# The transformer's preparation inside the first mixture, and unread TensorE products in the waits of router and rank counts

## The chip, the cores and the metric

The kernel runs on one core of a Trainium2 chip. The metric is the device time of one execution in microseconds (us). A core has five engines that run their own instruction streams and meet only in semaphores: TensorE (PE in the profile: matrix products and transposes, results in PSUM), VectorE (DVE), ScalarE (ACT), GpSimd (POOL), and SyncE (SP), which here only issues DMA transfers. The profile also gives the clock that was granted to TensorE, as a share of full speed; two levels occur, 0.50 (1.2 GHz) and 1.00 (2.4 GHz).

## The reference

The input is x of 4 batches, 512 positions and 128 channels, with a conditioning vector `cond` per batch (4×128), a context `ctx` (4×154×128) and two masks. Four blocks follow one another, each as a residual:

```
x = x + slot_attention(cond, ctx, layernorm(x))
x = x + shared_mixture(layernorm(x))        # top-1 of 7 experts, plus one shared expert for all
x = x + transformer(layernorm(x), cond, ctx, masks)
x = x + choice_mixture(layernorm(x))        # each expert takes its best rows

# inside the transformer, for each of 6 layers and each of 3 norms (self, cross, feed-forward)
gb = cond @ w.T + b;  g, be = split(gb, 2)
xn = ln(x) * (1 + g) + be
```

So the transformer needs, before its first layer: the normalized x (called h), the 18 pairs of gains and offsets (`ada`), the context with channels on the partitions (`ctx_t`), the rope tables, and each mask as a row in memory. All of these but h depend on inputs alone.

## The kernel before

x stays in SBUF as `main_x`, 128 partitions by 16 tiles of 128 rows. `program` (L2289) calls four stages in order, and each stage (and the router within a mixture) is a block of its own: an engine enters the next block when every engine has left this one. Where the trace shows an unconditional branch, an engine goes from one block to the next.

`route` (L1513) is called by both mixtures. VectorE takes the layer norm's statistics, GpSimd the root, VectorE the normalized tiles; TensorE transposes 16 tiles (L1566) and forms 16 products with the router's weights (L1571, logits, 8 columns wide); VectorE and ScalarE make the softmax. A float32 product or transpose of this kernel shows as up to two passes on TensorE (x32 for 16 products).

`shared_moe` (L1629) first chooses an expert per row on VectorE (L1903 to L1911), then counts on TensorE, by products with a triangle of ones and with ones (L1782, L1786), how many rows of each expert precede a row; VectorE makes target rows from the counts (L1917 to L1942; the last instructions release `PLACED`). From there two things run side by side. GpSimd scatters the rows, sorted by expert, into memory (L1754, 16 indirect DMAs), and SP loads them back in slots of 128 (L1741). TensorE meanwhile works the shared expert for the first half of the batches (`dense(FIRST)`, L1795 and L1804). Then come 22 slots of routed rows, each with its expert's weights; then `dense(REST)`, while GpSimd gathers each row's result (L1770, 16 indirect DMAs); last VectorE adds weight times gathered row to x (L1975). The order on every engine is the order of the code. VectorE writes all constants itself at the start (L1882 to L1893), and SP issues all weight loads inside this block, so that TensorE waits for the shared expert's weights before the counts.

`transformer` (L732) starts with `prepare` (L1396), a block of its own. SP loads the inputs; TensorE transposes `cond` and `ctx` and forms 36 products of 4 columns (L1467, 72 passes) of the norm weights with `cond`; VectorE takes the layer norm of x (L1474, L1478, root on GpSimd L1434, L1492) and adds bias and 1 to the products (L1498, L1503). Then the transformer's own block begins. Its pieces run in one hand-written plan in 28 steps (two batches overlap by steps), and every engine walks through the same plan. At its start GpSimd sets the ones rows of `k_hat[0]`, `v_aug` and `cv`; VectorE sets `o_ps` and the ones rows of `q_hat[0]` (ROWS_FIRST), walks through the first step (statistics A L1291, apply A L1302, rope L1311), and then sets the other ones rows (ROWS_LATER). SP writes query and key rows to memory and loads them back into `q_hat` and `k_hat`; the scores' maxima follow on TensorE (L1124) and VectorE (L1328).

Of the kernel before, what the change touches and what calls it, by code (L numbers as in the profile page):

```python
# [21 lines left out]
P = 128  # L22
# [709 lines left out]
def transformer(nc, x_sb, ident, passed, ins):  # L732
    with ExitStack() as ctx:
# [3 lines left out]
        h = sb("h", [P, TILES, D])  # L737
        ctx_t = sb("ctx_t", [P, BATCH, CK])
        ada = sb("ada", [P, LAYERS, 3, 2, BATCH])
        rope = sb("rope", [P, 4, SEQ])  # L740
        mask_d = nc.dram_tensor("tf_mask_rows", [BATCH, SEQ], BF16, kind="Internal").ap()
        cmask_d = nc.dram_tensor("tf_cmask_rows", [BATCH, CK], BF16, kind="Internal").ap()
        prepare(nc, x_sb, ident, ins, h, ctx_t, ada, rope, mask_d, cmask_d)


# [63 lines left out]
        w_a_loaded, w_c_loaded, w_e_loaded = sem("w_a_loaded"), sem("w_c_loaded"), sem("w_e_loaded")  # L809

# [37 lines left out]

        def c0(st, thread):

            return st.batch(thread) * QT
# [4 lines left out]
        def _(pool):  # L856
            set_ones(nc.gpsimd, k_hat[0]).then_inc(setup_done, 1)
            pool.wait_ge(setup_done, 1)
            nc.gpsimd.memset(v_aug[:, :, :, :, :], 1.0).then_inc(setup_done, 1)
            nc.gpsimd.memset(cv0[:, :, :], 1.0).then_inc(setup_done, 1)  # L860
            nc.gpsimd.memset(cv1[:, :, :], 1.0).then_inc(setup_done, 1)
            nc.gpsimd.memset(minus_half[:, :], -0.5).then_inc(setup_done, 1)
            pool.wait_ge(setup_done, CONSTANTS)

            def rstd_of(st, piece):
# [7 lines left out]
                    .then_inc(rstd_done[t], 1)  # L873

            def cut(n):
# [3 lines left out]
                def run(st, piece):  # L879
# [13 lines left out]
                    nc.gpsimd.tensor_tensor(p[:, 2, :], rest[:, 0:w], p[:, 1, :], ALU.subtract).then_inc(step, 1)  # L893
                return run
# [119 lines left out]
        def _(pe):  # L1014
# [48 lines left out]
            def values(st, piece, l_ps):  # L1063
                wait_l_read(pe, st, ("A", "lnT", 0))
# [127 lines left out]
            pe.wait_ge(setup_done, CONSTANTS)  # L1192
# [17 lines left out]
        def _(act):  # L1210
# [52 lines left out]
            act.wait_ge(setup_done, CONSTANTS)  # L1263
# [6 lines left out]
        def _(dve):  # L1270
# [27 lines left out]
            def ln_apply(st, piece):  # L1298
# [5 lines left out]
                last.then_inc(xh_done[t], 1)  # L1304

# [64 lines left out]
            for t in ROWS_FIRST:  # L1370
                set_ones(nc.vector, t).then_inc(rows_set, 1)
# [11 lines left out]
            def step(st):  # L1383
                work(st)
                if st.l is None and st.s0 == -2:
# [10 lines left out]
def prepare(nc, x_sb, ident, ins, h, ctx_t, ada, rope, mask_d, cmask_d):  # L1396

    with ExitStack() as ctx:
        mem = Memory(nc, ctx, "prep")
        sb, ps, sem = mem.sb, mem.ps, mem.sem  # L1400
        n_w = sb("n_w", [P, LAYERS * 3, 2 * D])
        n_b = sb("n_b", [P, LAYERS * 3 * 2])
        emb = sb("emb", [BATCH, D])
        emb_t = sb("emb_t", [P, BATCH])
        c_sb = sb("c_sb", [P, BATCH, 2, D])
        m8 = sb("m8", [BATCH, SEQ], U8)
        cm8 = sb("cm8", [BATCH, CTX], U8)
        mrow = sb("mrow", [BATCH, SEQ], BF16)
        cmrow = sb("cmrow", [BATCH, CK], BF16)
        stats = sb("stats", [P, TILES, 6])  # L1410
        mv = sb("mv", [P, TILES, 2])
        var_eps = sb("var_eps", [P, TILES])
        rstd = sb("rstd", [P, TILES])
        minus_half = sb("minus_half", [P, TILES])
        ct_ps = [ps(f"ct_ps{i}", [P, 2, P]) for i in range(2)]
        e_ps = ps("e_ps", [P, BATCH])
# [7 lines left out]
        with nc.Block() as block:  # L1424
# [47 lines left out]
            def _(dve):  # L1472
# [31 lines left out]
                dve.wait_ge(step, 5)  # L1504

EXPERTS = 8  # L1510
# [809 lines left out]
```

## Time and profile before

| what | value |
|---|---|
| time, three runs | 2980.86, 2991.83 (median), 3001.18 us |
| the profiled execution's own time | 2986.04 us |
| its span on the core | 2984.2 us |
| mean granted TensorE clock | 0.934 |
| busy: PE, DVE, ACT, POOL | 2637.3, 2065.9, 1659.0, 676.1 us |

| stage | from | to (us) |
|---|---|---|
| slot attention | 0 | 196.2 |
| router of the first mixture | 196.2 | 214.9 |
| choice, counts, target rows | 215.2 | 231.0 |
| dense first half beside the scatter | 231.0 | 255.2 |
| 22 slots | 255.8 | 333 |
| dense rest beside the gather, then the sums | 333 | 362.2 |
| preparation | 362.2 | 390.2 |
| transformer | 390.3 | 2827 |
| second router and mixture | 2827 | 2984 |

A row of a timeline gives the start, the duration, the engine, the line, what is written and read, and in brackets how long the engine had been idle and what ended that. Repeated instructions are joined in one row with their count.

### The profile page before, as it was taken

To read this page: it belongs to the slowest core of one execution; us is meant where nothing else is said; L and a number is where in the kernel's file an instruction comes from. 1 tells how busy PE (TensorE), PEld (TensorE's weight loads), DVE (VectorE), ACT (ScalarE), POOL (GpSimd) and SP (SyncE) were. 2 spreads that over 40 slices of the span, in tenths; PEclk is the share of its full clock that TensorE was granted. 3 is DMA by queue.
4 is the path that set the end of the run, shared out by engine and by line. 5 is a ranking of instruction groups with operands and counts; after the bars stand their busy time and mean duration, and the time that the engine had idled before them with its cause. 6 is when DMAs were issued, how large, how long until landed. Compare 5 with 4: busy or idle time off the path is not lost. (4 is left out here: it accounts for less than half of the span.)

```text
span 2984.2 us, 56173 instructions
## 1 busy us (share of the span) xinstructions
PE 2637.3 (88%) x15462; PEld 1198.3 (40%) x15463; DVE 2065.9 (69%) x5181; ACT 1659.0 (56%) x2916; POOL 676.1 (23%) x903
## 2 busy tenths in 40 slices
PE   5659747799999999999999999999999999997698
PEld 3345521234433444333443434434344343432276
DVE  7763446678777877778777787777877778752345
ACT  4642202456666666666666666666666666663244
POOL 4532221212122222212222122221212212111000
PEclk9979856899999999999999999999999999997689
DMA  0013221121222212212122121221212222111000
GB/s 34 1 32 107 76 70 43 48 68 43 64 73 54 78 39 69 73 52 76 40 72 73 50 74 42 73 70 53 65 51 73 59 64 63 48 30 29 11 11 25
DMA packets 82610, 162.12 MB, mean 54 GB/s; under 512 B 28374, under 2 KB 69170, under 8 KB 76754
## 3 DMA queue, kind: packets, MB, share of 16 engines
q1 hardware_dynamic: 81298, 156.49, 18.9%
q8 instruction: 144, 2.36, 0.3%
q0 software_dynamic: 1024, 2.10, 0.2%
q14 instruction: 144, 1.18, 0.1%
HBM read 119.95 MB, written 36.25 MB: 52 GB/s over the span
## 5 line engine op out<-in xcount | busy, mean ns | idle before, releaser
L1241 ACT ACTIVATE tf_probs<-tf_s_ps 128x512 f32<-128x512 f32 x2016 | 1122.8, 595 | 675.5 <-PE tf_s_ps L1152 438.7
L1328 DVE TENSOR_REDUCE tf_neg_maxM<-tf_m_ps 128x1 f32<-128x512 f32 x1536 | 966.9, 682 | 282.7 <-PE tf_m_ps L1124 279.7
L1152 PE MATMUL tf_s_ps<-tf_q_hat,tf_k_hat 76*128 76x512 bf16 x1536 | 530.2, 390 | 90.4 <-DMA tf_q_hat<-tf_max_partsM 50.3
L1124 PE MATMUL tf_m_ps<-tf_k_hat,tf_q_hat 73*128 73x512 bf16 x1536 | 510.6, 395 | 35.8 <-DMA tf_k_hat<-tf_mask_rows 26.2
L1178 PE MATMUL tf_o_ps<-tf_probs,tf_v_aug 128*9 128x512 f32 x3072 | 399.4, 598 | 0.4 <-ACT tf_probs L1241 0.2
L1336 DVE TENSOR_REDUCE tf_neg_maxC<-tf_m_ps 128x3 f32<-128x480 f32 (+2 forms) x552 | 311.0, 615 | 32.8 <-PE tf_m_ps L1135 31.4
L1152 PEld LDWEIGHTS tf_s_ps<-tf_q_hat,tf_k_hat 76*128 76x128 bf16 x1536 | 142.2, 98 | 443.1 <-ACT tf_probs L1241 266.0
L1124 PEld LDWEIGHTS tf_m_ps<-tf_k_hat,tf_q_hat 73*128 73x128 bf16 x1536 | 143.5, 98 | 335.4 <-DVE tf_neg_maxM L1328 195.7
L883 POOL TENSOR_TENSOR tf_roped<-tf_own,tf_partner 128x512 f32<-128x512 f32 (+1 forms) x96 | 103.8, 1081 | 400.5 <-DVE tf_partner L1311 400.5
L1135 PE MATMUL tf_m_ps<-tf_ck_hat,tf_cq_hat 73*128 73x160 bf16 x1536 | 179.6, 239 | 11.9 <-DMA tf_cq_hat<-tf_cq_rows 4.3
L1135 PEld LDWEIGHTS tf_m_ps<-tf_ck_hat,tf_cq_hat 73*128 73x128 bf16 x1536 | 118.6, 99 | 143.3 <-DVE tf_neg_maxC L1336 63.6
L1253 ACT ACTIVATE tf_o_sb<-tf_o_ps 128x512 f32<-128x512 f32 x192 | 115.2, 600 | 107.8 <-PE tf_o_ps L1188 87.0
L869 POOL TENSOR_SCALAR tf_var_epsC<-tf_mvC 128x4 f32<-128x4 f32 x24 | 5.5, 228 | 745.8 <-DVE tf_mvC L1295 745.8
L1363 DVE RECIPROCAL tf_denom<-tf_l_ps 128x16 f32<-128x16 f32 x192 | 48.2, 251 | 130.2 <-PE tf_l_ps L1095 129.1
L1156 PE MATMUL tf_s_ps<-tf_cq_hat,tf_ck_hat 76*128 76x512 bf16 x384 | 130.5, 389 | 7.9 <-DMA tf_cq_hat<-tf_max_partsC 6.1
L1280 DVE TENSOR_TENSOR tf_h<-tf_l_ps,tf_h 128x512 f32<-128x512 f32 x72 | 49.6, 689 | 119.7 <-PE tf_l_ps L1109 86.1
L869 POOL TENSOR_SCALAR tf_var_epsA<-tf_mvA 128x4 f32<-128x4 f32 x24 | 5.5, 228 | 521.4 <-DVE tf_mvA L1295 521.4
L1095 PE MATMUL tf_l_ps<-main_ident,tf_o_sb 128*128 128x128 f32 x768 | 114.8, 277 | 2.6 <-ACT tf_o_sb L1253 2.6
L1101 PE MATMUL tf_l_ps<-tf_xn_tE,tf_w_e 128*128 128x512 f32 x192 | 107.8, 649 | 2.3 <-ACT tf_xn_tE L1216 2.3
L1060 PE MATMUL tf_l_ps<-tf_xn_tA,tf_w_a 128*128 128x512 f32 x192 | 104.3, 629 | 1.3 <-ACT tf_xn_tA L1216 1.0
L1184 PE MATMUL tf_o_ps<-tf_probs,tf_cv 128*9 128x512 f32 x768 | 102.1, 604 | 0.2
L1188 PE MATMUL tf_o_ps<-tf_probs,tf_cv 32*9 32x512 f32 x768 | 101.6, 599 | 0.0
(349 smaller groups left out, 3498.7 us busy)
## 6 DMA issues: line engine op xcount, KB each, us to landing
tf_q_hat<-tf_q_rows SPq DMA_DIRECT2D x24, 1152.0 KB
tf_k_hat<-tf_k_rows SPq DMA_DIRECT2D x72, 384.0 KB
tf_cq_hat<-tf_cq_rows SPq DMA_DIRECT2D x24, 1152.0 KB
tf_q_rows<-tf_parts_q SPq DMA_DIRECT2D x24, 384.0 KB, 2.6
tf_k_rows<-tf_parts_k SPq DMA_DIRECT2D x24, 384.0 KB, 2.5
tf_cq_rows<-tf_parts_cq SPq DMA_DIRECT2D x24, 384.0 KB, 2.5
tf_ck_hat<-tf_ck_rows SPq DMA_DIRECT2D x72, 120.0 KB
moe_w_in<-in_m_in_dram SPq DMA_DIRECT2D x8, 512.0 KB, 6.9
```

Of the source, the lines that this page charges most:

```text
L1060: return mm(l_ps[:, :], w[:, n, :], xn_t[piece[0]][:, :], start=True, stop=True)
L1095: last = tr(l_ps[:, q * P:(q + 1) * P], o_sb[g % 2][:, q * P:(q + 1) * P], ident[:, :])
L1101: return mm(l_ps[:, :], w_e[:, 1 + n, :], xn_t["E"][:, :], start=True, stop=True)
L1124: mm(m_banks[st.bank_of("M", piece)][:, :], q_hat[b][0:ROWS_MAX, head, q * P:(q + 1) * P], k_hat[b][0:ROWS_MAX, head, :], start=True, stop ...
L1135: last = mm(m_banks[st.bank_of("M", piece)][:, c:c + CK], cq_hat[0:ROWS_MAX, head, q * P:(q + 1) * P], ck_hat[0:ROWS_MAX, head, :], start= ...
L1152: last = mm(out[:, :], k_hat[b][0:ROWS_ALL, head, kt * P:(kt + 1) * P], q_hat[b][0:ROWS_ALL, head, :], start=True, stop=True)
L1156: last = mm(out[:, :], ck_hat[0:ROWS_ALL, head, 0:P], cq_hat[0:ROWS_ALL, head, :], start=True, stop=True)
L1178: last = mm(o_ps[32 * j:32 * j + HD + 1, :], v_aug[:, b, kt, 4 * g + j, :], probs[(4 * m + j) % PROBS][:, :], start=(kt == 0), stop=(kt == 3),
L1241: nc.scalar.activation(probs[c % PROBS][:, :], s_banks[st.bank_of("S", piece)][:, :], ACT.Exp)\
L1253: nc.scalar.activation(o_sb[i % 2][:, :], o_ps[:, :], ACT.Copy).then_inc(o_copied, 1)
L1328: nc.vector.tensor_reduce(neg_max["M"][:, piece[2]:piece[2] + 1], m_banks[st.bank_of("M", piece)][:, :], AX.X, ALU.max, negate=True).then_ ...
L1336: nc.vector.tensor_reduce(neg_max["C"][:, f:f + w], m_banks[st.bank_of("M", piece)][:, 0:w * CK].rearrange("p (f k) -> p f k", f=w), AX.X, ...
```

## The change

`prepare` is taken out. `ctx_t` and `cond_t` come transposed from the host (a change of layout of the inputs). Its tiles live in an object `Start`, made ahead of the first mixture. Its work goes to five places:

- loads: `route` issues, behind its own weights, eight loads that `shared_moe` hands it (`preload`): the triangle, `cond_t`, norm weights and biases, masks, and the shared expert's weights. The context and the rope tables are loaded behind the routed experts.
- mask rows: VectorE makes them once the target rows are placed.
- adaptive-norm products: TensorE does 8 of the 36 behind the first dense half (`ada_products(0)`) and 28 behind the last (`ada_products(1)`), into a free part of a PSUM bank. VectorE adds bias and 1 at the end of the mixture.
- sums and statistics: VectorE adds the gathered rows batch by batch, each batch with a semaphore of its own, and takes each batch's statistics at once, between and behind the last dense batches. GpSimd takes the root of the first four tiles behind its last gather.
- h: four tiles at the end of the mixture; the other twelve, and the statistics of the last four tiles, in the transformer's first step ahead of ROWS_LATER.

In the transformer the ones rows of `q_hat[0]` are set behind the first apply, GpSimd's set-up stands behind its first root, and TensorE waits for it only at `values`. In the mixture, VectorE's constants but `rank` go to GpSimd. Last, `keep_clock` puts products of 128×512 whose result nobody reads on TensorE: two at the start of each router and one behind its logits, one at the start of the first mixture's block and three behind the counts.

```diff
 def route(...):
+                keep_clock(2)
                 for b in range(BATCH):
 ...
                 last.then_inc(logits_ready, 1)
+                keep_clock(1)
 def shared_moe(...):
+        def preload(sp):
+            sp.dma_start(before[:, :], ins["m1_before"]).then_inc(loaded_before, 16)
+            sp.dma_start(emb_t[:, :], ins["cond_t"]).then_inc(loaded_n, 16)
 ...
+            sp.dma_start(n_w[:, :, :], ins["n_w"]).then_inc(loaded_n, 16)
+            sp.dma_start(w_in[:, SHARED, :, :], ins["m0_in"][SHARED]).then_inc(loaded_shared, 16)
 ...
+                def ada_products(part):
+                    for a in range(*ADA_PARTS[part]):
+                        last = mm(ada_out[:, a * BATCH:(a + 1) * BATCH], n_w[:, a // 2, a % 2 * D:(a % 2 + 1) * D],
+                                  emb_t[:, :], start=True, stop=True)
+                    last.then_inc(ada_ready, 1)
+                def keep_clock(times):
+                    for _ in range(times):
+                        mm(xt_bank[:, :], ident[:, :], x_t[:, 0:SEQ], start=True, stop=True)
+                keep_clock(1)
+                pe.wait_ge(loaded_before, 16)
 ...
                 last.then_inc(ranked, 1)
+                keep_clock(3)
+                pe.wait_ge(loaded_shared, 32)
 ...
+                ada_products(0)
+                pe.wait_ge(loaded, 32 * NULL)
                 turn_x(0, 0)
                 slots_in_step(step, 2, 2 + FULL)(pe)
                 dense(REST, up, down)
+                ada_products(1)
 ...
-                v.memset(zeros[:, :], 0.0).then_inc(choice, 1)
-                v.memset(ones[:, :], 1.0).then_inc(choice, 1)
 def transformer(...), VectorE:
+                if t == "A" and first_step(st):
+                    for rows in ROWS_FIRST:
+                        set_ones(nc.vector, rows).then_inc(rows_set, 1)
 ...
-            for t in ROWS_FIRST:
-                set_ones(nc.vector, t).then_inc(rows_set, 1)
```

How the code's order changes on VectorE, from the last dense batches to the transformer's first rope products; a row is line, operation, tiles and shape, and xN joins N of them. Before:

```order
L1948 TENSOR_TENSOR moe_hid<-moe_u_ps,moe_gate 128x512 x8
L1954 TENSOR_TENSOR main_x<-moe_o_ps,main_x 128x512 x2
L1975 SCALAR_TENSOR_TENSOR main_x<-moe_y,moe_weight,main_x 128x128 x16
L1720 UNCONDITIONAL_BRANCH
L1471 UNCONDITIONAL_BRANCH
L1474 BN_STATS prep_stats<-main_x 128x6 x16
L1478 BN_AGGR prep_mv<-prep_stats 128x2 x16
...
L1492 TENSOR_SCALAR tf_h<-main_x,prep_mv,prep_rstd 128x128 x16
L1498 TENSOR_TENSOR tf_ada<-prep_g_ps,prep_n_b 128x144
...
L847 MEMSET tf_q_hat 64x4096
L1291 BN_STATS tf_statsA<-tf_h 128x6 x4
```

The same place now (`moe_y` are the gathered rows, `tf_mv_x` mean and variance of x):

```order
L1964 TENSOR_TENSOR main_x<-moe_o_ps,main_x 128x512
L1985 SCALAR_TENSOR_TENSOR main_x<-moe_y,moe_weight,main_x 128x128 x4
L1992 BN_STATS tf_stats_x<-main_x 128x6 x4
L1996 BN_AGGR tf_mv_x<-tf_stats_x 128x2 x4
L2014 TENSOR_SCALAR tf_h<-main_x,tf_mv_x,tf_rstd_x 128x128 x4
L1985 SCALAR_TENSOR_TENSOR main_x<-moe_y,moe_weight,main_x 128x128 x4
L2020 TENSOR_TENSOR tf_ada<-moe_xt_ps,moe_n_b 128x144
...
L1308 BN_STATS tf_statsA<-tf_h 128x6 x4
L1312 BN_AGGR tf_mvA<-tf_statsA 128x2 x4
L1319 TENSOR_SCALAR tf_xhA<-tf_h,tf_mvA,tf_rstdA 128x128 x4
L842 MEMSET tf_q_hat 64x4096
```

The sixteen sums have become four groups (the last two are shown), the statistics of x stand inside the mixture, only four of the sixteen normalized tiles are made there, and the memset of `q_hat` has moved behind the apply (L1319).

TensorE from the logits to the first dense product. Before:

```order
L1566 MATMUL route_t_ps<-main_ident,moe_xn 128x128 x16
L1571 MATMUL route_logits<-route_w,moe_x_t 128x8 x16
L1542 UNCONDITIONAL_BRANCH
L1774 UNCONDITIONAL_BRANCH
L1782 MATMUL moe_ht_ps<-moe_chosen,moe_before 128x128
L1786 MATMUL moe_ht_ps<-moe_chosen,moe_ones 128x128
```

Now (`route_spare` and, at L1781, `moe_xt_ps` are the banks that the unread products write):

```order
L1499 MATMUL route_spare<-main_x,main_ident 128x512 x2
L1507 MATMUL route_t_ps<-main_ident,moe_xn 128x128 x16
L1512 MATMUL route_logits<-route_w,moe_x_t 128x8 x16
L1499 MATMUL route_spare<-main_x,main_ident 128x512
...
L1781 MATMUL moe_xt_ps<-moe_x_t,main_ident 128x512
L1789 MATMUL moe_ht_ps<-moe_chosen,moe_before 128x128
...
L1781 MATMUL moe_xt_ps<-moe_x_t,main_ident 128x512 x3
L1804 MATMUL moe_u_ps<-moe_x_t,moe_w_in 128x512
```

The products that are read have kept their order; the unread ones stand ahead of the transposes, behind the logits, and around the counts.

TensorE at the two places of the adaptive-norm products now (`moe_ht_ps` and `moe_o_ps` are the mixture's, `moe_n_w` the norm weights):

```order
L1774 MATMUL moe_xt_ps<-moe_emb_t,moe_n_w 128x4 x8
L1823 MATMUL moe_xt_ps<-main_ident,moe_slot_x 128x128 x2
...
L1774 MATMUL moe_xt_ps<-moe_emb_t,moe_n_w 128x4 x28
L1691 UNCONDITIONAL_BRANCH
L1030 UNCONDITIONAL_BRANCH
L1069 MATMUL tf_l_ps<-main_ident,tf_xhA 128x128 x4
```

Eight stand ahead of the first slot's transposes (L1823), and 28 are the mixture's last work on TensorE.

## Rows read from the trace of the kernel before

**Rows 1.** Stretches: length, busy PE, PEld, DVE, ACT, POOL (counts); granted clock, DMA share, GB/s.
```profile
220.20:223.40 3.20, 3.20 (x15) 3.20 (x16) 0.00 (x0) 0.00 (x0) 0.00 (x0) 0.50 1.11 331
223.60:225.70 2.10, 2.09 (x20) 2.00 (x18) 0.00 (x0) 0.00 (x0) 0.00 (x0) 1.00 0.93 264
257.60:260.90 3.30, 3.30 (x4) 1.29 (x5) 0.00 (x0) 0.00 (x0) 0.00 (x0) 0.50 0.98 295
354.10:356.40 2.30, 0.00 (x0) 0.00 (x0) 0.67 (x1) 0.00 (x0) 1.85 (x2) 1.00 0.20 57
356.60:362.20 5.60, 0.00 (x0) 0.00 (x0) 4.29 (x16) 0.00 (x0) 0.00 (x0) 0.50 0.05 13
362.20:390.20 28.00, 17.94 (x81) 17.04 (x81) 10.73 (x57) 0.00 (x0) 4.04 (x5) 0.50 0.36 134
560.00:2660.00 2100.00, 1995.32 (x12385) 832.26 (x12389) 1614.72 (x3605) 1328.96 (x2311) 474.96 (x594) 0.98 0.23 61
```

**Rows 2.** Timeline of preparation and entry to the transformer (SPq: a DMA issue).
```profile
373.71 15.52 PE L1467 MATMUL prep_g_ps<-prep_emb_t,prep_n_w 128*128 128x4 f32 x72 [4.62 <-DMA prep_n_b<-in_n_b_dram]
...
370.73 4.19 DVE L1492 TENSOR_SCALAR tf_h<-main_x,prep_mv,prep_rstd 128x128 f32<-128x128 f32 x16 [1.28 <-POOL prep_rstd L1434]
...
390.28 0.36 SPq L1003 DMA_DIRECT2D tf_w_c<-in_w_c_dram  x1
```

**Rows 3.** Timeline of TensorE and VectorE, from the router to the counts.
```profile
201.66 4.49 PE L1566 MATMUL route_t_ps<-main_ident,moe_xn 128*128 128x128 f32 x16 [17.51 <-DVE moe_xn L1595]
205.94 6.84 PE L1571 MATMUL route_logits<-route_w,moe_x_t 128*128 128x8 f32 x32
220.20 0.80 PE L1782 MATMUL moe_ht_ps<-moe_chosen,moe_before 128*128 128x128 f32 x2 [7.43 <-DMA moe_w_out<-in_m_out_dram]
...
215.29 0.17 DVE L1882 MEMSET moe_zeros<- 128x128 f32 x1 [0.58 <-PEq L1542]
...
215.56 0.43 DVE L1885 MEMSET moe_rank<- 128x16 f32 x8
...
216.99 0.29 DVE L1903 TENSOR_REDUCE moe_top<-moe_probs 128x16 f32<-128x128 f32 x1
...
219.03 0.17 DVE L1911 TENSOR_SCALAR moe_weight<-moe_weight 128x16 f32<-128x16 f32 x1
```

**Rows 4.** Timeline of GpSimd, the first copy of sorted rows.
```profile
255.34 0.53 POOL L1764 COPY moe_slot_x<-moe_sorted_sb 128x128 f32<-128x128 f32 x2 [3.78 <-DMA moe_sorted_sb<-moe_sorted_x]
```

**Rows 5.** Timeline of TensorE, GpSimd and VectorE at the mixture's end.
```profile
346.74 7.31 PE L1804 MATMUL moe_o_ps<-moe_w_out,moe_hid 128*128 128x128 f32 x64
...
355.31 0.94 POOL L1770 DMA_INDIRECT moe_y<-moe_sorted_y,moe_read_row_u  x1 [0.30 <-issue]
...
357.90 4.29 DVE L1975 SCALAR_TENSOR_TENSOR main_x<-moe_y,moe_weight,main_x 128x128 f32<-128x128 f32 x16 [3.13 <-DMA moe_y<-moe_sorted_y,moe_read_row_u]
```

**Rows 6.** Timelines at the transformer's front; the last two rows: root of 16 tiles, a load's KB and landing.
```profile
390.30 3.51 POOL L847 MEMSET tf_k_hat<- 64x4096 int32 x1 [19.61 <-POOLq L1424]
...
397.28 1.04 POOL L872 TENSOR_TENSOR tf_rstdA<-tf_var_epsA,tf_minus_half 128x4 f32<-128x4 f32 x1
...
391.88 3.47 DVE L847 MEMSET tf_q_hat<- 64x4096 int32 x1 [0.91 <-issue]
395.38 0.87 DVE L1291 BATCH_NORM_STATS2 tf_statsA<-tf_h 128x6 f32<-128x128 f32 x4
...
436.42 1.89 DVE L1328 TENSOR_REDUCE tf_neg_maxM<-tf_m_ps 128x1 f32<-128x512 f32 x3 [13.03 <-PE tf_m_ps L1124]
...
401.73 6.67 PE L1060 MATMUL tf_l_ps<-tf_xn_tA,tf_w_a 128*128 128x512 f32 x8 [1.03 <-ACT tf_xn_tA L1216]
...
392.11 0.43 SPq L918 DMA_DIRECT2D tf_w_a<-in_w_a_dram  x1
...
L1434 POOL TENSOR_TENSOR prep_rstd<-prep_var_eps,prep_minus_half 128x16 f32<-128x16 f32 x1 | 2.9, 2938 | 0.1
...
tf_w_a<-in_w_a_dram SPq DMA_DIRECT2D x1, 320.0 KB, 4.5
```

More of the change, by code:

```diff
@@ L729, in loop_steps, with transformer @@
         run(Step(s))
-def transformer(nc, x_sb, ident, passed, ins):
+def transformer(nc, x_sb, ident, start, passed, ins):
     with ExitStack() as ctx:
@@ L1747, in _ @@
                                  slot_y[:, begin:end, :]).then_inc(sent, 16)
+                sp.wait_ge(m_sent, 32)
+                sp.wait_ge(loaded_r, 32)
             @block.gpsimd
             def _(pool):
+                nc.gpsimd.memset(zeros[:, :], 0.0).then_inc(constant_set, 1)
+                nc.gpsimd.memset(ones[:, :], 1.0).then_inc(constant_set, 1)
+                for t in range(TILES):
+                    last = nc.gpsimd.memset(fills[:, :, t:t + 1], float(t * P))
+                last.then_inc(constant_set, 1)
+                for j in range(SLOTS):
+                    last = nc.gpsimd.memset(slot_no[:, j:j + 1, :], float(j))
+                last.then_inc(constant_set, 1)
+                nc.gpsimd.memset(cmrow[:, :], MASKED).then_inc(constant_set, 1)
+                nc.gpsimd.memset(start.minus_half[:, :], -0.5).then_inc(constant_set, 1)
                 pool.wait_ge(choice, PLACED)
@@ new lines, in measure @@
+                def measure(b):
+                    for t in range(b * QT, (b + 1) * QT):
+                        last = v.bn_stats(start.stats[:, t, :], x_sb[:, t, :])
+                    last.then_inc(measured, 1)
+                    dve.wait_ge(measured, 3 * b + 2)
+                    for t in range(b * QT, (b + 1) * QT):
+                        last = v.bn_aggr(start.mv[:, t, :], start.stats[:, t, :])
+                    last.then_inc(measured, 1)
+                for b in REST:
+                    hidden(b)
@@ new lines, in _ @@
+                dve.wait_ge(o_free, len(FIRST) + SLOTS + 2)
+                add_expert(0)
+                measure(0)
+                add(REST[0])
+                add_expert(1)
+                measure(1)
+                add(REST[1])
+                dve.wait_ge(o_free, BATCH + SLOTS + 2)
+                add_expert(2)
+                measure(2)
+                dve.wait_ge(rstd_steps, 2)
+                dve.wait_ge(measured, 3)
+                for t in range(QT):
+                    v.tensor_scalar(start.h[:, t, :], x_sb[:, t, :], start.mv[:, t, 0:1], start.rstd[:, t:t + 1],
+                                    ALU.subtract, ALU.mult)
```

281 lines of the change are left out of this document (132 added, 149 removed).

## The prediction

> **What bounds the kernel now.** I read the page for the shares, then a table of stretches with the granted clock, and then the rows of each engine from the first router to the first scores of the transformer, which is all the ground that the change touches besides the second router. The page's chain of waits covers only the last stage, so every path below is followed, from an instruction back to what released it. Three quarters of the time is the transformer's steady part: from 560 to 2660 us TensorE is busy 1995 of 2100 us at a granted clock of 0.98 [rows 1]. The change has no instruction there. What it can move is two serial stretches ahead of it.
>
> The first is the preparation, 362.2 to 390.2 us, at clock 0.50 throughout [rows 1]. Nothing of the next stage begins before it ends: the transformer's first load is issued at 390.28 [rows 2]. Within it the adaptive-norm products are last: 72 passes that start at 373.71 and take 15.52 us [rows 2], 0.214 us each, 4 columns wide. The reader is to see that these passes, busy without a gap, did not raise the clock.
>
> The second is router and ranks. The logits' 32 passes take 6.84 us at the low clock; VectorE then sets constants from 215.29, does its first real operation of the mixture at 216.99 and its last before the counts at 219.03; TensorE starts the counts at 220.20, and its row says that a load, of the shared expert's weights, released it [rows 3].
>
> **The change part by part.** Times are in the frame of the trace of before.
>
> *Router and ranks.* Four sets of constants leave VectorE for GpSimd, which is idle there; only the set for `rank`, 0.43 us, and a memset of 0.06 stay ahead. So the first reduction starts at 215.29 + 0.43 + 0.06 = 215.78 instead of 216.99, 1.2 us earlier, and the operation of 219.03 ends at 218.0 instead of 219.20 [rows 3]. The weights now load during the router, so this end is what releases the counts: 218.0 for 220.20, **−2.2**, of which I take −2.1 for one more semaphore.
>
> *Counts.* 34 passes took 5.5 us: 15 are recorded in 3.20 us at the low clock and 20 in 2.10 us at the high one, the clock having risen between [rows 1]. All low they take 34 × 0.213 = 7.2 us, all high 34 × 0.105 = 3.6. They now start earlier against that rise, and a filler product stands shortly ahead. I take **+0.5** (−1.9 to +1.7).
>
> *Dense half and scatter.* A warmer first dense half, or three fillers ahead of it, gain nothing. The slots' first copy on GpSimd at 255.34 waited 3.78 us for the load of sorted rows [rows 4], which stands behind GpSimd's 16 scatters, and these start with the ranks. TensorE's dense work ends just before that copy. So what matters there is only what is added to TensorE behind it: the first 8 adaptive-norm products, 16 passes, 1.7 us at 0.107 (half the row's 0.214) to 3.4 us at 0.214, of which some 0.5 us are covered now (the dense work ends about when that copy starts). If the fillers have warmed the dense half, it ends earlier and covers them whole. I take **+0.6** (0 to +2.9). That the clock is low for 3.3 us just behind [rows 1] costs the same before and now, or half of it either way, ±1.6.
>
> *The end of the mixture.* TensorE ends at 346.74 + 7.31 = 354.05, VectorE's sums of the experts wait for the last of 16 gathers and end at 362.19 [rows 5]. Now 28 products, 56 passes, follow on TensorE, and VectorE takes the gathers batch by batch, so that 12 of its 16 sums and the first statistics lie under the dense half. On VectorE's side the last gather is issued by 356.25 and landed at 357.90, when the sums began; GpSimd's root for four tiles takes 1.04 + 0.3 and ends at 357.7; four normalizations at 4.19/16 and four sums at 4.29/16 end at 360.1 [rows 2, 5, 6]. On TensorE's side the clock is still high at 354.1 to 356.4 and low from 356.6 [rows 1]. With the fall at the same place 23 passes run at 0.107 and 33 at 0.214: 354.05 + 2.5 + 7.1 = 363.6. Held high throughout they end at 360.0, low throughout at 366.0. TensorE is therefore last, and then the additions and the change of block follow, which took 390.28 − 389.23 = 1.05 us [rows 2]. The transformer enters at 364.65 instead of 390.28: **−25.6** (−29.1 with the clock held, VectorE then last; −23.2 all low).
>
> The Trainium skill, "SBUF — State Buffer", section "Who interferes with whom", has a VectorE instruction with two SBUF inputs contend with a GpSimd instruction that reads SBUF, and the 12 sums that now run beside the gathers are of that form. By that rule the gather chain would be late by up to 12 × 0.27 = 3.2 us, VectorE's side would end at 363.3, still ahead of TensorE's 363.6, and the sum would stay.
>
> *The front of the transformer.* VectorE's memset of `q_hat[0]`, 3.47 us with 0.91 ahead of it, stood in front of the first statistics, which began at 395.38, 5.10 us after entry [rows 6]. Now they begin right behind the memset of `o_ps`, 0.75 us after entry: **−4.35**. The memset moves behind the first apply, where VectorE has nothing until TensorE's first products, which start at 401.73 [rows 6], are through. The load of w_a keeps its distance from entry: issued 1.83 us after it, landed 4.5 later [rows 6], at 6.35; TensorE needs it at 401.73 − 390.28 − 4.35 = 7.1. It leaves 0.75 us, so none of the gain is lost to it, but it is next late. GpSimd's memsets, now behind its first root, are a little over 6 us, from 390.30 to some time before that root at 397.28 [rows 6]; they end before the first rope product needs GpSimd.
>
> VectorE gets 12 normalizations more, 12 × 0.262 = 3.1 us [rows 2], and the statistics of four tiles, about 1.1, ahead of the memsets of the other rows. Its place for them is 13.03 us of idle time before the first maximum [rows 6]. They wait for GpSimd's root of 12 tiles, which lies between 1.04 (4 tiles) and 2.94 (16 tiles) [rows 6]; I take 2.3, which puts the last memset's end some 0.5 us past the earliest start of that maximum. The normalized rows of the later tiles aren't read before. **Net −3.85** (−4.4 to −2.5).
>
> *Second router.* It gets fillers and no loads. The fillers lie in waits there, so they cost nothing, and unless they lift the clock they give nothing: **0**.
>
> *Loads.* 2.3 MB of adaptive-norm weights and the rope tables move into router and mixture. Nothing waits for them at the end unless the expert loads, behind which rope now stands, were late; I take 0.
>
> The sum is −2.1 + 0.5 + 0.6 − 25.6 − 3.85 = **−30.5 us**, against the profiled execution's 2986.04 us (span 2984.2). That one is 5.8 below the median of the runs, 2991.83, which spread over 20 us. The mean of all four is 2990.0, and I set the forecast against it: 2990.0 − 30.5 = 2959.5, **2960**.
>
> **The rivals.**
> *A: the fillers work.* If the clock is high from the first transposes on, the logits' 6.84 us halve, −3.4 [rows 3], in both routers, and the counts take 3.6 instead of the 6.0 that I assumed, −2.4; together −9.2: **2951**, and 2947 if the last products stay fast too (−3.5). For it: two fillers of 1.7 us stand ahead of the transposes, where TensorE idled 17.51 us [rows 3]. Against it: TensorE went through transposes and logits almost without a gap and stayed at 0.50 [rows 3]; and only a few us of wide products are added. The Trainium skill, "TensorE: Matmul & The Clock Gate", section "Why this matters for your kernels", advises to leave no idle gaps between bursts, which is what the fillers do; its Part 4 says that transposes on TensorE don't keep the clock as products do, which speaks the other way, and the low clock in the transposes here agrees with it.
>
> *B: the pieces cost more.* All 56 last passes at the low clock (+2.4), the first 16 uncovered at the low clock (+2.3), counts all low (+1.2), VectorE's memsets late by 2 us more: −30.5 + 7.9 = −22.6, **2967**. For it: thin passes did not raise the clock for 15.5 us.
>
> *C: slower.* The steady part meets the clock otherwise. A dip of the clock costs half its length: 3.3 us low, as in 257.6 to 260.9 [rows 1], cost 1.65. The whole transformer is shifted against whatever times the falls. One more dip in each of its 24 steps (six layers by four batches) is +40 us: −30.5 + 40 = +9, **2999**; it decides from 30.5/1.65 = 19 steps on. Against it: TensorE is busy 95% there and the clock is 0.98, so there is little idle time for a fall to start in.
>
> *D: the preparation is hidden already*, and removing it does nothing. Excluded by the rows: the transformer's first load and first statistics both come behind its last instruction [rows 2, 6].
>
> **How the numbers follow.** Forecast 0.60, A 0.16, B 0.18, C 0.03, the rest 0.03 a larger gain by causes that I don't see. The likeliest case's own range is 2953 to 2967, from the bounds of the counts, the last products and the spread of the runs shown. The range that leaves out no more than 2 in 10 takes in most of A and B: 2945 to 2971. A change of 1% is about what a measurement of this kernel can tell from none; it lies at 2960.1, right at the forecast. So the forecast's 0.60 falls in two halves: with A and the larger gain, 0.30 + 0.16 + 0.03, and a little more since 2959.5 is just below the line, faster has 0.52; B, the other half and what is left make 0.45 the same; slower 0.03.
>
> **What would show it.** In the profile of the changed kernel: the transformer's first load some 28 us earlier than 390.28 (−2.1 + 0.5 + 0.6 − 25.6 = −26.6, so near 363.7); the counts starting near 218 and released by VectorE; TensorE's last products of the mixture ending after VectorE's last sum, with a fall of the clock inside them; the first statistics 0.75 us after entry; the first maximum 4 us closer to entry, at about 46.1 − 3.85 = 42.3; and from there on the same length as before. I am wrong if the logits run at the high clock (A), if entry comes later than 368 (B), or if the time from the first maximum to the second router differs by over 3 us (C).

## The result and the profile after

The changed kernel takes 2962.27 us (median of eight runs, 2957.74 to 2973.47), the kernel before 2989.3 (eight runs, 2980.86 to 3001.18). The ratio is 0.9913, with an interval of 0.989 to 0.9935: about 27 us less, where 30.5 had been worked out from 2990. That is a little under the 1% at which the prediction drew its line, and the interval reaches over it; the prediction had given 0.52 to more than 1% and 0.45 to less.

The profiled execution of the changed kernel spans 2962.3 us, 22.0 less than that of before (21.98 before rounding). The stretches below are differences of starts and ends in the timelines. The first is slot attention, which the change doesn't touch.

| stretch (us) | before | after | difference | predicted |
|---|---|---|---|---|
| start to first statistics of the router | 196.71 | 200.76 | +4.05 | 0 |
| to the start of the counts | 23.49 | 21.49 | −2.00 | −2.1 |
| counts | 5.49 | 7.40 | +1.91 | +0.5 |
| counts' end to placed rows | 5.34 | 5.36 | 0 | 0 |
| placed rows to the last dense product | 123.02 | 123.87 | +0.85 | +0.6 |
| last dense product to the transformer's entry | 36.23 | 10.17 | −26.06 | −25.6 |
| entry to the first maximum | 46.14 | 46.78 | +0.64 | −3.85 |
| first maximum to the second router | 2391.11 | 2390.16 | −0.95 | 0 |
| second router to the end | 156.71 | 156.27 | −0.44 | 0 |

Without the bad luck of the first stretch the execution gained 26.0 us. Two terms were off: the counts, and the transformer's front. The transformer's first load, put near 363.7, was issued at 369.05, which is 365.0 without those 4.05 us.

The timeline of TensorE in the changed kernel, in the router and at the counts; the row of logits and the two rows of counts answer to [rows 3]:

```profile
200.76 3.75 PE L1499 MATMUL route_spare<-main_x,main_ident 128*128 128x512 f32 x4 [12.57 <-PEq L101]
205.70 4.48 PE L1507 MATMUL route_t_ps<-main_ident,moe_xn 128*128 128x128 f32 x16 [1.19 <-DVE moe_xn L1537]
209.98 6.83 PE L1512 MATMUL route_logits<-route_w,moe_x_t 128*128 128x8 f32 x32
...
222.25 0.77 PE L1789 MATMUL moe_ht_ps<-moe_chosen,moe_before 128*128 128x128 f32 x2 [0.95 <-DVE moe_weight L1915]
222.82 6.83 PE L1793 MATMUL moe_ht_ps<-moe_chosen,moe_ones 128*128 128x128 f32 x32
```

and stretches of the same kernel, with the columns of [rows 1]:

```profile
200.80:204.60 3.80, 3.72 (x4) 1.11 (x4) 3.77 (x24) 0.00 (x0) 1.30 (x3) 0.50 0.47 88
204.80:208.00 3.20, 2.20 (x9) 1.19 (x9) 3.12 (x18) 0.74 (x2) 2.47 (x3) 1.00 0.85 351
208.20:216.80 8.60, 8.60 (x41) 8.16 (x40) 1.46 (x6) 2.73 (x4) 0.00 (x0) 0.50 0.50 205
222.30:229.60 7.30, 7.30 (x35) 7.30 (x35) 0.00 (x0) 0.00 (x0) 0.00 (x0) 0.50 0.97 315
358.90:361.60 2.70, 2.70 (x26) 2.70 (x26) 2.62 (x9) 0.00 (x0) 2.26 (x3) 1.00 0.19 49
361.80:367.90 6.10, 6.10 (x29) 6.02 (x29) 2.46 (x12) 0.00 (x0) 0.96 (x1) 0.50 0.05 12
```

The counts are now released by VectorE (`moe_weight`) and no longer by a load. Behind the two unread products in front the clock rose, from 204.8 to 208.0 (with the same products it stayed at 0.50 there in both_mended, as it did without them in no_fillers), but that fell into the transposes, which wait for VectorE's normalized tiles one by one and took 4.48 us as before (4.49). When the logits ran, the clock had fallen, and they took 6.83 us. The counts ran low from end to end.

The end of the mixture and the entry, on TensorE, VectorE and SP, answering to [rows 2, 5]:

```profile
351.57 7.31 PE L1813 MATMUL moe_o_ps<-moe_w_out,moe_hid 128*128 128x128 f32 x64
358.71 9.20 PE L1774 MATMUL moe_xt_ps<-moe_emb_t,moe_n_w 128*128 128x4 f32 x56
...
362.80 1.11 DVE L2014 TENSOR_SCALAR tf_h<-main_x,tf_mv_x,tf_rstd_x 128x128 f32<-128x128 f32 x4 [0.70 <-POOL tf_rstd_x L1765]
363.83 1.13 DVE L1985 SCALAR_TENSOR_TENSOR main_x<-moe_y,moe_weight,main_x 128x128 f32<-128x128 f32 x4
368.02 0.31 DVE L2020 TENSOR_TENSOR tf_ada<-moe_xt_ps,moe_n_b 128x144 f32<-128x144 f32 x1 [3.06 <-PE moe_xt_ps L1774]
...
369.05 0.36 SPq L1020 DMA_DIRECT2D tf_w_c<-in_w_c_dram  x1
```

VectorE is through with its sums at 364.96 and then waits 3.06 us for TensorE's 56 passes. The table of stretches shows the clock falling inside these, at about 361.7: 26 passes are recorded in 2.70 us ahead of it, 29 in 6.10 behind it.

The transformer's front on VectorE and GpSimd, answering to [rows 6], with the row of the first apply (VectorE's idle time ahead, then what ended it):

```profile
369.62 0.81 DVE L1308 BATCH_NORM_STATS2 tf_statsA<-tf_h 128x6 f32<-128x128 f32 x4
...
372.53 5.78 DVE L1319 TENSOR_SCALAR tf_xhA<-tf_h,tf_mvA,tf_rstdA 128x128 f32<-128x128 f32 x4 [1.57 <-POOL tf_rstdA L884]
379.22 3.47 DVE L842 MEMSET tf_q_hat<- 64x4096 int32 x1 [0.91 <-issue]
...
398.36 3.17 DVE L1413 TENSOR_SCALAR tf_h<-main_x,tf_mv_x,tf_rstd_x 128x128 f32<-128x128 f32 x12 [9.37 <-POOL tf_rstd_x L874]
...
414.68 1.12 DVE L842 MEMSET tf_ck_hat<- 64x1280 int32 x1 [0.21 <-issue]
415.83 2.49 DVE L1348 TENSOR_REDUCE tf_neg_maxM<-tf_m_ps 128x1 f32<-128x512 f32 x4
...
372.56 3.51 POOL L842 MEMSET tf_k_hat<- 64x4096 int32 x1
376.12 2.05 POOL L862 MEMSET tf_v_aug<- 128x2304 f32 x1
```

The first statistics do start 0.57 us after entry, 4.5 earlier than before. But the apply behind them takes 5.78 us, and ends 9.26 us after entry, where before it ended at 9.19 (a group's time is its span, so 5.78 here is not four long instructions but four that wait). GpSimd's two memsets lie over it. The view of that line gives the single instructions (least, median and longest in ns):

```profile
L1319 DVE TENSOR_SCALAR tf_xhA<-tf_h,tf_mvA,tf_rstdA x4: 1929/2765/3611, 372.5 to 376.4; 128x128 f32<-128x128 f32 x4
```

The longest, 3611 ns, is about the length of the first memset (3.51 us), the shortest, 1929, about that of the second (2.05 us).

### The profile page after: what moved, and what is told of

Read it like the earlier page. It is cut to its first block and busy times, and to the rows that moved or that the text cites. A ratio compares the mean times of both kernels' runs of the same rounds, so it can differ in the third digit from the quotient of the medians.

```text
span 2962.3 us, 56181 instructions
## 1 busy us (share of the span) xinstructions
PE 2647.2 (89%) x15473; PEld 1196.4 (40%) x15474; DVE 2065.9 (70%) x5136; ACT 1657.8 (56%) x2916; POOL 678.0 (23%) x944
## 3 DMA queue, kind: packets, MB, share of 16 engines
q1 hardware_dynamic: 80933, 156.50, 19.2%
## 5 line engine op out<-in xcount | busy, mean ns | idle before, releaser
L1383 DVE RECIPROCAL tf_denom<-tf_l_ps 128x16 f32<-128x16 f32 x192 | 47.9, 250 | 129.5 <-PE tf_l_ps L1114 128.4
```

## The experiments

Each kernel starts from the changed one unless it says otherwise. The table's stretches come from one profiled execution of each kernel. One execution's whole time can't tell 5 us here, since slot attention alone differed by 4 us and the steady part by up to 10 between executions.

| run | to counts | counts | router to placed | dense end to entry | apply | entry to maximum | span |
|---|---|---|---|---|---|---|---|
| changed kernel | 21.49 | 7.40 | 34.25 | 10.17 | 5.78 | 46.78 | 2962.3 |
| setup_behind_apply | 21.50 | 7.39 | 34.25 | 10.71 | 1.12 | 42.12 | 2953.7 |
| v_aug_twice | 21.50 | 7.39 | 34.25 | 7.94 | 5.78 | 46.45 | 2957.5 |
| k_hat_twice | 21.51 | 7.39 | 34.25 | 10.73 | 7.28 | 48.27 | 2958.2 |
| front_as_before | 21.50 | 7.39 | 34.26 | 10.88 | 1.11 | 46.62 | 2958.8 |
| before_with_front | 23.53 | 5.53 | 34.39 | 36.28 | 1.12 | 41.39 | 2976.2 |
| no_fillers | 21.50 | 7.40 | 34.25 | 10.35 | 5.78 | 46.78 | 2957.4 |
| products_early | 21.51 | 7.39 | 34.26 | 7.15 | 5.78 | 46.79 | 2958.1 |
| products_in_waits | 21.50 | 7.40 | 34.26 | 7.15 | 5.78 | 46.78 | 2958.7 |
| both_mended | 21.50 | 7.39 | 34.25 | 7.14 | 1.11 | 42.13 | 2943.1 |
| counts_held | 24.06 | 7.39 | 36.81 | 9.72 | 5.78 | 46.81 | 2963.8 |
| counts_held_8 | 23.55 | 5.45 | 34.35 | 9.25 | 5.78 | 46.82 | 2963.8 |
| warm_counts | 21.50 | 4.81 | 31.66 | 7.15 | 1.11 | 42.11 | 2952.8 |

### The front: is it the memsets?

**setup_behind_apply**

```diff
                 if t == "A" and first_step(st):
-                    pool.wait_ge(rstd_done["A"], 1)
+                    pool.wait_ge(xh_done["A"], 1)
                     set_up()
```

> The changed kernel, with GpSimd's set-up memsets (k_hat, v_aug, cv) waiting for VectorE's first apply instead of standing right behind GpSimd's first root. Theory: the apply (four tensor_scalar, 5.78 us in the changed kernel's trace, 1.12 us before) is held up by these memsets, so it takes 1.1 us again; the time from the transformer's entry to its first maximum falls from 46.78 by 4.6 to 42.2 us, and the kernel is 4 to 5 us faster. Rival 1: the apply is slow for another reason (it is the first use of what the mixture left): 5.8 us again, no gain. Rival 2: the apply is short, but the set-up, or w_a's load, is then what TensorE waits for, so that the front keeps 45 us or more.

The apply took 1.12 us and the front 42.12, 4.66 less. Timeline of VectorE and GpSimd in this run:

```profile
369.12 1.12 DVE L1319 TENSOR_SCALAR tf_xhA<-tf_h,tf_mvA,tf_rstdA 128x128 f32<-128x128 f32 x4 [1.57 <-POOL tf_rstdA L884]
...
370.29 3.51 POOL L842 MEMSET tf_k_hat<- 64x4096 int32 x1 [1.21 <-DVE tf_xhA L1319]
```

The median of four runs is 2958.26, ratio to before 0.9898 (0.9882 to 0.9915). It lies 4.0 us below the changed kernel's, close to the 4.66 of the stretch, but the two intervals overlap. Both rivals are out: the apply is short as soon as the memsets are behind it, and nothing else takes the place of the wait.

**v_aug_twice**

```diff
                 pool.wait_ge(setup_done, 2)
+                nc.gpsimd.memset(v_aug[:, :, :, :, :], 1.0).then_inc(setup_done, 1)
+                pool.wait_ge(setup_done, 3)
                 nc.gpsimd.memset(v_aug[:, :, :, :, :], 1.0).then_inc(setup_done, 1)
```

> The changed kernel with the memset of v_aug (2.05 us on GpSimd) done twice in the set-up. Theory (memsets hold up the apply): the apply gets longer by that memset, from 5.78 to about 7.8 us, and the front from entry to the first maximum from 46.8 to 48.8. Rival (another reason): 5.8 us again, and the front keeps its length, as GpSimd has 6.6 us of idle time behind the set-up.

The expectation missed: the apply stayed at 5.78 us. VectorE and GpSimd in this run:

```profile
366.53 5.78 DVE L1321 TENSOR_SCALAR tf_xhA<-tf_h,tf_mvA,tf_rstdA 128x128 f32<-128x128 f32 x4 [1.57 <-POOL tf_rstdA L886]
...
366.55 3.51 POOL L842 MEMSET tf_k_hat<- 64x4096 int32 x1
370.12 2.05 POOL L862 MEMSET tf_v_aug<- 128x2304 f32 x1
372.22 2.05 POOL L864 MEMSET tf_v_aug<- 128x2304 f32 x1
```

The apply ends at 372.31, right after the second memset (372.17), and the third, from 372.22, no longer holds it up. So each further memset doesn't lengthen the apply by its own length: the instructions get through where one memset ends and the next begins, some at each gap. The dose had been put behind the place where it acts.

**k_hat_twice** puts it ahead of that place:

```diff
                 pool.wait_ge(setup_done, 2)
+                set_ones(nc.gpsimd, k_hat[0]).then_inc(setup_done, 1)
+                pool.wait_ge(setup_done, 3)
                 nc.gpsimd.memset(v_aug[:, :, :, :, :], 1.0).then_inc(setup_done, 1)
```

> The changed kernel with the memset of k_hat's ones rows (3.51 us on GpSimd) done twice, ahead of that of v_aug. Doubling v_aug's memset left the apply at 5.78 us; its last instruction ended between the second and the third memset. Theory (two applies get through after each memset, and the next ones wait for the next memset): two pass behind the first k_hat memset, two behind the second, so the apply takes 3.51 + 3.51 + 0.2 = 7.2 us, and the front 48.2. Rival (the apply's length has nothing to do with the memsets): 5.8 us, front 46.8.

```profile
369.77 7.28 DVE L1321 TENSOR_SCALAR tf_xhA<-tf_h,tf_mvA,tf_rstdA 128x128 f32<-128x128 f32 x4 [1.57 <-POOL tf_rstdA L886]
...
369.80 7.10 POOL L842 MEMSET tf_k_hat<- 64x4096 int32 x2
```

7.28 us and a front of 48.27, as expected (7.2 and 48.2): it is the memsets, and by gaps. The Trainium skill, "SBUF — State Buffer", section "Who interferes with whom", says that VectorE in a two-port mode and GpSimd lock each other out for a whole instruction, that who issues first holds the ports, and that a tensor_scalar can enter such a mode. These rows agree with the lockout, with 5.78 for 1.12 us. On who comes first they don't: the apply is recorded 0.03 us ahead of the memset (369.77 and 369.80) and yet is the one that waits. Not every pair does so: VectorE's memset of `q_hat` beside GpSimd's of `k_hat` took 3.47 us before [rows 6] and 3.47 alone in the changed kernel.

**front_as_before** puts the memset of q_hat[0] ahead of the first statistics and GpSimd's set-up ahead of its first root.

```diff
+            set_up()
...
-                if t == "A" and first_step(st):
-                    pool.wait_ge(rstd_done["A"], 1)
-                    set_up()
...
+            for t in ROWS_FIRST:
+                set_ones(nc.vector, t).then_inc(rows_set, 1)
             work = run_plan({
```

> The changed kernel with the transformer's front put back: GpSimd's set-up first, the memset of q_hat[0] ahead of the first statistics; the twelve normalizations stay in the first step. Theory (the 4.35 us gained at the statistics are lost in the apply): the apply starts 5 us later after entry and takes 1.1 us, ends at 9.3 us after entry as in the changed kernel, and from entry to the first maximum it is 46 to 47 us again. Rival (the front's move is worth something after all): 49 us or more.

46.62 us from entry to the first maximum, beside 46.78 with the changed front: as it stood, this part of the change was worth nothing.

**before_with_front** does this part alone, in the kernel before, with the set-up behind the apply.

```diff
+                if t == "A" and st.l is None and st.s0 == -2:
+                    pool.wait_ge(xh_done["A"], 1)
+                    set_up()
...
-            for t in ROWS_FIRST:
-                set_ones(nc.vector, t).then_inc(rows_set, 1)
```

> The kernel before with the front's part of the change alone, with the set-up behind the apply: the memset of q_hat[0] behind the first apply, GpSimd's set-up waiting for that apply. Theory (the predicted 4.35 us are there when nothing blocks the apply): from entry to the first maximum 46.14 - 4.35 = 41.8 us. Rival (something else than the apply is late, such as w_a's load or the set-up): 44 us or more.

41.39 us, 4.75 less than before, 0.4 more of a gain than expected. So the gain that the prediction saw is there once the memsets are out of the apply's way. setup_behind_apply's 42.12 is 0.73 us more. About half of that is the price of the twelve normalizations and their statistics in the first step, by which VectorE's memsets end late: there the maximum starts 0.98 us behind the start of TensorE's score products, here 0.62. In the changed kernel itself the score products start at 414.67 and the maximum at 415.83, 1.16 behind, so it is 0.54 us late, where the prediction had 0.5. The other half lies ahead of the score products, and no run separates it.

### The unread products and the counts

**no_fillers** takes every `keep_clock` out.

```diff
-                keep_clock(2)
...
-                keep_clock(1)
...
-                keep_clock(3)
```

> The changed kernel without any unread product. Theory: the fillers give nothing where it counts, since logits and counts ran at the low clock with them too; the span from the router's start to the placed rows is 32 to 34.3 us (34.29 with fillers), the lower end if the clock rises within the counts as it did before; the first dense half is up to 3 us longer on TensorE, hidden behind the scatter; the time is the same within 4 us. Rival (the fillers carry part of the gain): 5 us or more are lost, in the counts or at the first slot.

The logits and counts take what they took with the products, and router to placed rows 34.25 us again. The first dense half ends 22.68 us after the placed rows instead of 21.40, but the first slot starts at 24.93 instead of 24.81. The one time, 2959.16, lies among the changed kernel's. The unread products gave nothing that these figures show.

In this run too the counts stayed at 7.4 us, so it isn't the unread products that make them longer than before. What is left is the earlier start, or something else that the change brought. **counts_held** leaves the unread products out as well, and delays that start again by work on VectorE whose result is overwritten.

```diff
...
+                for n in range(10):
+                    v.memset(chosen[:, :, :], 0.0).then_inc(held, 1)
+                    dve.wait_ge(held, n + 1)
                 v.memset(first[:, 0:1], 0.0).then_inc(choice, 1)
```

> The changed kernel without unread products, and with ten chained memsets on VectorE (about 2 us) ahead of the choice, so that the counts start as late after the router's start as in the kernel before, 23.5 us instead of 21.5. In before, and in the run of before with the changed front, the clock rose some 3 us into the counts and they took 5.5 us; in every kernel with the earlier counts it did not rise in them, and they took 7.4. Theory (the 2 us gained ahead of the counts are lost again in them, since the clock rises with respect to when the products start): counts of 5.5 us, and 34.3 us from the router's start to the placed rows, as with the earlier start. Rival (something else of the change, such as the loads, keeps the clock low): counts of 7.4 us, and 36.3 us.

The start came at 24.06 us, past the aim, and the counts took 7.39: this speaks for the rival, or for a miss by half a us. **counts_held_8** has eight memsets for ten:

> As the run with ten chained memsets, with eight: ten had put the start of the counts at 24.06 us after the router's start, 0.6 past that of the kernel before (23.49), and the counts took 7.39 us. One memset was worth 0.256 us, so eight give 23.55. Theory (the rise depends on where the products start, to within half a us): counts of 5.5 us, 34.4 us from the router's start to the placed rows. Rival (something else of the change keeps the clock low in the counts): 7.4 us and 36.3.

```profile
220.74 0.77 PE L1787 MATMUL moe_ht_ps<-moe_chosen,moe_before 128*128 128x128 f32 x2 [7.48 <-DVE moe_weight L1915]
221.30 4.89 PE L1791 MATMUL moe_ht_ps<-moe_chosen,moe_ones 128*128 128x128 f32 x32
```

With the start at 23.55 the counts took 5.45 us, and router to placed rows was 34.35. So the 2 us gained ahead of the counts were lost within them, by where the clock's rise falls: all else of the change but the unread products is in this run, and those no_fillers had ruled out. The start decides to within half a us: 23.49, 23.53 and 23.55 have the rise inside, 21.5 (nine executions) and 24.06 don't. Each of the later starts is one execution, so how often the rise comes at them isn't shown.

**warm_counts** closes the gap ahead of the counts with unread products, on top of both mends (below; the edit is shown against that kernel).

```diff
-                pe.wait_ge(loaded_n, 80)
-                ada_products(0)
+                keep_clock(1)
+                mm(xt_bank[:, 0:2 * P], ident[:, :], x_t[:, 0:2 * P], start=True, stop=True)
                 pe.wait_ge(loaded_before, 16)
...
```

> Both mends (set-up behind the apply, adaptive-norm products in waits: here 12 behind the counts, 6 behind the first dense half, 18 last), and at the mixture's start one unread product of 128x512 and one of 128x256, which together end where the counts start, without a gap. Theory (TensorE busy without a gap ahead of the counts raises the clock early in them): counts of 4.6 us instead of 7.4, 31.5 us from the router's start to the placed rows instead of 34.25, and a time 2.8 us below the run with both mends, 2946 beside its 2948. Rival (the clock stays low in the counts whatever stands ahead): 7.4 us, and the same time as with both mends. Rival 2 (the unread products are late and delay the counts): the counts start later than 21.6 us.

```profile
219.68 1.06 PE L1784 MATMUL moe_xt_ps<-moe_x_t,main_ident 128*128 128x256 f32 x2
220.83 0.76 PE L1790 MATMUL moe_ht_ps<-moe_chosen,moe_before 128*128 128x128 f32 x2
221.39 4.25 PE L1794 MATMUL moe_ht_ps<-moe_chosen,moe_ones 128*128 128x128 f32 x32
```

The counts start at once behind the last product, at the same 21.50 us, and take 4.81; router to placed rows is 31.66, 2.6 less. In this execution unread products do what they are for. They close the gap and are also more work than the one product in the changed kernel, 0.95 us ahead of its counts; which of the two raised the clock the run doesn't separate. In the whole time it can't be seen: the median of six runs is 2949.55 (ratio 0.9879, 0.9859 to 0.9899) beside 2948.45 without them.

### The end of the mixture

**products_early** and **products_in_waits** move the adaptive-norm products.

```diff
-        ADA_PARTS = ((0, 8), (8, N_ADA))
+        ADA_PARTS = ((0, 34), (34, N_ADA))
```

> The changed kernel with 34 of the 36 adaptive-norm products behind the first dense half and 2 at the mixture's end (8 and 28 before). Theory (TensorE's last products end the mixture, VectorE next, 3.0 us earlier): the time from TensorE's last dense product to the transformer's entry falls from 10.17 by 3.0 us to 7.2, not further; in exchange the first slot starts later by 5.5 us at the high clock or up to 11 at the low one. Rival (VectorE's chain already ends the mixture): 10 us as now. Rival 2 (only TensorE matters): about 2 us.

The second of them:

```diff
-        ADA_PARTS = ((0, 8), (8, N_ADA))
+        ADA_PARTS = ((0, 6), (6, 18), (18, N_ADA))
...
-                keep_clock(1)
+                pe.wait_ge(loaded_n, 80)
+                ada_products(0)
...
-                keep_clock(3)
+                ada_products(1)
...
-                pe.wait_ge(loaded_n, 80)
-                ada_products(0)
...
-                ada_products(1)
+                ada_products(2)
...
```

> The changed kernel with the adaptive-norm products in place of unread ones in the mixture: 6 at its start, 12 behind the counts, 18 at its end, none behind the first dense half. Theory: 18 products lie in waits and cost nothing; the last 36 passes end ahead of VectorE, so the time from the last dense product to entry falls by 3.0 us to 7.2; the first slot no longer waits for products, -0.5 to -0.8. Together -3.5 us. Rival (thin products leave the clock low where wide fillers raised it): the first dense half is 3 us longer and ends behind the scatter, which takes most of it back.

In both, entry comes 7.15 us after the last dense product, 3.0 less than in the changed kernel. The end of VectorE and SP's first load in products_early:

```profile
366.36 1.13 DVE L1985 SCALAR_TENSOR_TENSOR main_x<-moe_y,moe_weight,main_x 128x128 f32<-128x128 f32 x4
367.53 0.31 DVE L2020 TENSOR_TENSOR tf_ada<-moe_xt_ps,moe_n_b 128x144 f32<-128x144 f32 x1
...
368.56 0.36 SPq L1020 DMA_DIRECT2D tf_w_c<-in_w_c_dram  x1
```

VectorE no longer waits ahead of L2020: it is the last. TensorE was the bound, and VectorE, 3.0 us earlier, the next one; the prediction had this order, with 3.5 us between them. The price of the early products is seen too: the first slot starts 30.42 us after the placed rows for 24.81, so products_early loses 5.6 us there for the 3.0. In products_in_waits the first slot starts at 24.84; the half us expected there isn't there, since the scatter sets that start.

**both_mended** joins products_in_waits and setup_behind_apply.

> The two edits together: set-up behind the apply, and the adaptive-norm products in the mixture's waits. Theory: -4.6 and -3.5 us, about 8 us below the changed kernel, so some 35 us or 1.2% below the kernel before; the interval clear of 0.99. Rival (what is gained at the front is waited for at the first maximum, where VectorE's memsets end): 4 us below the changed kernel or less.

7.14 and 42.13 us at the two places, and a median of 2948.45 us over four runs; ratio to before 0.9866, interval 0.9842 to 0.9889. The change made so is clear of 1%, some 14 us below the changed kernel. The two stretches explain 7.7 of these. The rest isn't explained by the edits: of the 19.2 us between the two profiled executions, 4.3 lie in slot attention and 6.8 between the first maximum and the second router, where executions differ anyway.

## Why the prediction was right, and where not

The total was 30.5 us of gain by the sum, and the stretches give 26.0. Front and counts missed by 5.9 us together, so that the median lies only 2.3 us from the forecast is partly luck: 1.4 us of gain came in the last two stretches, where none was forecast and executions scatter by more. The bulk was right by its own steps: the preparation of 28 us went to 10.17 − 7.15 = 3.0 us of products that stick out and a chain on VectorE behind the last dense half. **The end of the mixture** came within 0.5 us (−26.06 for −25.6), with the clock falling inside the last products, as worked out, TensorE last and VectorE 3 us earlier (products_early). How close it came is partly luck too: in the eight executions that leave this part as it is, the stretch took 7.94 to 10.88 us. In v_aug_twice, with 7.94, the clock still stood at 1.00 5.2 us after the last dense product, where in the changed kernel it had fallen by 2.9. The contention of the twelve sums with the gathers, set beside that step, was small: of GpSimd's rows for the gathers

```profile
353.93 1.02 POOL L1756 DMA_INDIRECT moe_y<-moe_sorted_y,moe_read_row_u  x1 [0.30 <-issue]
355.26 0.94 POOL L1756 DMA_INDIRECT moe_y<-moe_sorted_y,moe_read_row_u  x1 [0.30 <-issue]
...
360.25 1.08 POOL L1756 DMA_INDIRECT moe_y<-moe_sorted_y,moe_read_row_u  x1 [0.31 <-issue]
```

two, both beside VectorE's sums, show 1.02 and 1.08 us instead of 0.94, about 0.2 us of the 3.2 that were set as the limit. That the sums cause it, no run tests.

**The front** is the step that failed: "Now they begin right behind the memset of o_ps, 0.75 us after entry: −4.35." They did, but the prediction then let GpSimd's memsets, moved behind the first root, run beside the first apply at no cost. It had asked only whether GpSimd would be free in time for the rope, not what the memsets would run beside. That cost 4.66 us (setup_behind_apply), and +0.64 came where −3.85 was forecast. The rules of the Trainium skill, "SBUF — State Buffer", section "Who interferes with whom", had been weighed for the sums, where they mattered little, and not for the place where the change newly laid a long GpSimd instruction over a VectorE one. The bound of −4.4 to −2.5 was too narrow because the price of that overlap was taken as none.

**The counts** were mis-sized: +0.5 was taken, within −1.9 to +1.7, and it was +1.9. The −2.0 ahead of them was right, so that router and ranks together gave 0.07 us. The prediction saw that they would start earlier against the rise of the clock, but took 0.5 us for it where losing the rise costs 1.9. The reason is in counts_held_8: the rise had lain in the counts of before because of when they started.

**The 8 early products** cost 24.81 − 24.75 = 0.06 us at the first slot, not 0.6: the dense half was warm, ended early and covered them, the case the prediction named and gave less weight. The +0.85 of that stretch lies in and behind the slots; over all executions it is 123.0 to 123.9 with and without the change, apart from products_early (129.5) and counts_held_8 (125.0). The second router gave 0 as said, at 18.57 us before and 18.55 after, from its first statistics to the first instruction of VectorE in the next block.

Of the rivals, A (the fillers work) is out for the changed kernel: logits and counts were cold. What the prediction had against it, that TensorE goes through transposes and logits almost without a gap and yet stays low, held for the logits (8.60 us at 0.50). Of B's pieces one came, counts at the low clock throughout; the 56 last passes were not all low, and neither the first 16 passes nor VectorE's memsets cost what B set for them. C did not happen: from the first maximum to the second router it was 2390.16 for 2391.11 us, though executions with the same steady part scatter there, from 2383 (both_mended) to 2394 (counts_held), more than most terms of the sum.

## What to carry to other kernels

When a set-up instruction is moved off one engine's path, look at what it will now run beside, not only at whether its result is ready in time: GpSimd memsets over a VectorE apply took back the whole gain, and a wait one instruction later returned it. A wait of TensorE is worth more filled with products that are needed than with unread ones; unread ones paid only in the run where they led without a gap into the work that they were to warm. A gain ahead of a short burst of products can be lost in the burst, by where the clock's rise falls, so cost the burst at both clocks and compare stretches, not whole times.

## What was not expected of the hardware

GpSimd's memsets of 3.51 and 2.05 us held four tensor_scalar of VectorE (128×128 float32, statistics as scalars) to 5.78 us instead of 1.12; two slipped through at the end of each memset (7.28 with the first memset doubled, 5.78 with a third one behind). VectorE's own memset was not held up (3.47 us beside GpSimd's and alone).

The same 34 passes of the counts took 7.39 to 7.40, 5.45 to 5.53 or 4.81 us, in kernels that differ for them in when they started and what stood just ahead, and half a us of start (23.55 or 24.06) decided between the first two. Why it is so sharp, the runs don't say.
